# Attention output computed transposed, with fp32 values as the stationary operand and the probabilities scaled beforehand

## The diff under test

The values stay fp32, straight from their tile, and are now the stationary operand (128 partitions by 64 columns); the transposed fp32 probabilities are the moving operand, 256 columns at a time. Two head groups of one half write partitions 0 to 63 and 64 to 127 of one bank, so that the output comes out transposed; the transposes of the output are gone. As scaling per token can no longer be done on that output, GpSimd scales each head's probabilities before they are transposed. The row sums come from the accumulator output of the exponentials. The fp16 split, its remainder and the division of the output are removed. Three of the four copies of transposed probabilities move from ScalarE to VectorE. The null logit leaves the score instruction, and a small minimum per half is added. Several tiles get a second buffer, semaphores are kept per group, every engine has a new order, and a batch is now spread over four steps (19 steps in all, against 17).

```diff
-        kvs = sb("kvs", [128, NH + 2 * D])
-        vaug = sb("vaug", [128, 2, D + 1], F16)
+        kvs = sb("kvs", [128, 2, NH + 2 * D])
...
-        qT = sb("qT", [128, PAIRS, T])
-        kT = sb("kT", [128, T])
+        qT = sb("qT", [128, 2, PAIRS, T])
+        kT = sb("kT", [128, 2, T])
+        nnt = sb("nnt", [128, NH])
         nnl = sb("nnl", [128, 2, NH])
         ssb = sb("ssb", [128, HGS, HG, T])
-        nm = sb("nm", [128, NH])
+        mx = sb("mx", [128, NH])
+        nm = sb("nm", [128, 2, NH])
         pnd = sb("pnd", [128, NH])
         pn = sb("pn", [128, 2, NH])
-        pr = sb("pr", [128, 2, HG, T])
-        pTh = sb("pTh", [128, 2, HG, T], F16)
-        pTl = sb("pTl", [128, 2, HG, T], F16)
-        den = sb("den", [128, HG])
+        pr = sb("pr", [128, HGS, HG, T])
+        pT = sb("pT", [128, HGS, HG * T])
+        rsum = sb("rsum", [128, 2, NH])
+        den = sb("den", [128, NH])
         rden = sb("rden", [128, 2, NH])
-        on = sb("on", [128, NH, D])
         an = sb("an", [128, NH])
-        oT = sb("oT", [128, PAIRS, T])
+        oT = sb("oT", [128, 2, PAIRS, T])
         anT = sb("anT", [NH, T])
...
-            SB, PTB, OB, MB, XB = (bk[0], bk[1]), bk[2], bk[3], bk[4], bk[5]
+            SB, PTB, PB, MB, XB = (bk[0], bk[1]), bk[2], bk[3], bk[4], bk[5]
...
             def probs_T(m, g):
                 if not live(m):
                     return
-                pe.wait_ge(c_exp, 4 * m + g + 1)
-                if later(m) or g >= 1:
-                    pe.wait_ge(e_pl, 4 * m + g)
+                pe.wait_ge(e_pn[g], m + 1)
+                if g >= 1:
+                    pe.wait_ge(c_pT[g - 1], m + 1)
+                elif later(m):
+                    pe.wait_ge(c_pT[3], m)
                 for i in range(HG):
-                    last = tr(PTB[:, i * T:(i + 1) * T], pr[:, g % 2, i, :], ident)
-                last.then_inc(t_pT, 1)
-            def values(m, g):
-                if not live(m):
-                    return
-                pe.wait_ge(e_pl, 4 * m + g + 1)
-                if g == 0:
-                    pe.wait_ge(g_v, 2 * m + 2)
-                if later(m) or g >= 1:
-                    pe.wait_ge(e_on, 4 * m + g)
-                for i in range(HG):
-                    o = OB[:, i * (D + 1):(i + 1) * (D + 1)]
-                    mm(o, pTh[:, g % 2, i, :], vaug[:, 0, :], start=True, stop=False)
-                    mm(o, pTh[:, g % 2, i, :], vaug[:, 1, :], start=False, stop=False)
-                    last = mm(o, pTl[:, g % 2, i, :], vaug[:, 0, :], start=False, stop=True)
-                last.then_inc(t_av, 1)
+                    last = tr(PTB[:, i * T:(i + 1) * T], pr[:, g, i, :], ident)
+                last.then_inc(t_pT[g], 1)
+            def values(m, half):
+                if not live(m):
+                    return
+                pe.wait_ge(c_pT[2 * half], m + 1)
+                pe.wait_ge(c_pT[2 * half + 1], m + 1)
+                if half == 1:
+                    pe.wait_ge(c_oT[0], m + 1)
+                elif later(m):
+                    pe.wait_ge(c_anT, m)
+                else:
+                    pe.wait_ge(one["a_xnT"], NG)
+                for w in range(0, HG * T, 256):
+                    for r in range(2):
+                        last = mm(XB[D * r:D * r + D, w:w + 256], kvs[:, m % 2, NH + D:], pT[:, 2 * half + r, w:w + 256],
+                                  start=True, stop=True)
+                last.then_inc(t_av[half], 1)
...
-            def outputs_T(m, half):
-                if not live(m):
-                    return
-                pe.wait_ge(e_on, 4 * m + 2 * half + 2)
-                if half == 1:
-                    pe.wait_ge(c_oT, 2 * m + 1)
-                elif later(m):
+            def null_weights_T(m):
+                if not live(m):
+                    return
+                pe.wait_ge(g_an, m + 1)
+                pe.wait_ge(c_oT[1], m + 1)
+                tr(XB[0:NH, 0:T], an[:], ident).then_inc(t_anT, 1)
+            def project(m):
+                if not live(m):
+                    return
+                pe.wait_ge(c_oT[0], m + 1)
+                pe.wait_ge(c_oT[1], m + 1)
+                pe.wait_ge(c_anT, m + 1)
+                if later(m):
                     pe.wait_ge(c_out, m)
-                for c in range(4 * half, 4 * half + 4):
-                    last = tr(XB[:, (c % 4) * T:(c % 4 + 1) * T], on[:, 2 * c:2 * c + 2, :].rearrange("p h d -> p (h d)"),
-                              ident)
-                last.then_inc(t_oT, 1)
-            def null_weights_T(m):
-                if not live(m):
-                    return
-                if live(m + 2):
-                    pe.wait_ge(c_kv, m + 3)
                 else:
-                    pe.wait_ge(c_kT, B)
-                pe.wait_ge(g_an, m + 1)
-                tr(MB[0:NH, 256:256 + T], an[:], ident).then_inc(t_anT, 1)
-            def project(m):
-                if not live(m):
-                    return
-                pe.wait_ge(c_oT, 2 * m + 2)
-                pe.wait_ge(c_anT, m + 1)
+                    pe.wait_ge(one["v_nvw"], 1)
                 for c in range(PAIRS):
-                    mm(XB[:, 0:H], oT[:, c, :], wo[:, c, :], start=(c == 0), stop=False)
-                mm(XB[:, 0:H], anT[:], nvw[:], start=False, stop=True).then_inc(t_out, 1)
+                    mm(PB[:, 0:H], oT[:, m % 2, c, :], wo[:, c, :], start=(c == 0), stop=False)
+                mm(PB[:, 0:H], anT[:], nvw[:], start=False, stop=True).then_inc(t_out, 1)
             def null_value():
-                pe.wait_ge(one["a_xnT"], NG)
+                pe.wait_ge(one["a_xnT"], NG - 1)
                 pe.wait_ge(one["g_nvblk"], 1)
                 pe.wait_ge(one["a_wo"], 2)
                 for c in range(PAIRS):
-                    last = mm(XB[0:NH, 0:H], nvblk[:, c, :], wo[:, c, :], start=(c == 0), stop=(c == PAIRS - 1))
+                    last = mm(PB[0:NH, 0:H], nvblk[:, c, :], wo[:, c, :], start=(c == 0), stop=(c == PAIRS - 1))
                 last.then_inc(one["p_nvw"], 1)
             def step(n):
-                p, x = n - 1, n + 1
-                outputs_T(p, 0)
-                queries(x, 0)
-                probs_T(n, 0)
-                values(p, 3)
-                queries(x, 1)
-                keys_values(x)
-                outputs_T(p, 1)
-                null_weights_T(p)
-                probs_T(n, 1)
-                values(n, 0)
-                if live(p):
-                    project(p)
-                else:
-                    null_value()
-                queries_T(x, 0)
-                keys_T(x)
-                probs_T(n, 2)
-                values(n, 1)
-                scores(x, 0)
-                queries_T(x, 1)
-                values(n, 2)
-                probs_T(n, 3)
-                scores(x, 1)
+                probs_T(n - 2, 1)
+                null_weights_T(n - 3)
+                scores(n - 1, 0)
+                queries(n, 0)
+                queries(n, 1)
+                probs_T(n - 2, 2)
+                values(n - 2, 0)
+                probs_T(n - 2, 3)
+                scores(n - 1, 1)
+                keys_values(n)
+                values(n - 2, 1)
+                probs_T(n - 1, 0)
+                project(n - 3)
+                queries_T(n, 0)
+                queries_T(n, 1)
+                keys_T(n)
...
             def exps(m, g):
                 if not live(m):
                     return
-                act.wait_ge(e_s, 4 * m + g + 1)
-                if later(m) or g >= 2:
-                    act.wait_ge(t_pT, 4 * m + g - 1)
+                act.wait_ge(e_nm[g // 2], m + 1)
+                if later(m):
+                    act.wait_ge(t_pT[g], m)
                 for i in range(HG):
-                    last = fn(pr[:, g % 2, i, :], ssb[:, g, i, :], ACT.Exp, scale=-1.0,
-                              bias=nm[:, HG * g + i:HG * g + i + 1])
-                last.then_inc(c_exp, 1)
+                    h = HG * g + i
+                    last = fn(pr[:, g, i, :], ssb[:, g, i, :], ACT.Exp, scale=-1.0, bias=nm[:, m % 2, h:h + 1],
+                              accum_out=rsum[:, m % 2, h:h + 1])
+                last.then_inc(c_exp[g], 1)
             def null_probs(m, half):
                 if not live(m):
                     return
-                act.wait_ge(g_pnd, 2 * m + half + 1)
+                act.wait_ge(g_pnd[half], m + 1)
+                if older(m):
+                    act.wait_ge(g_an, m - 1)
                 hs = slice(8 * half, 8 * half + 8)
-                fn(pn[:, m % 2, hs], pnd[:, hs], ACT.Exp).then_inc(c_pn, 1)
+                fn(pn[:, m % 2, hs], pnd[:, hs], ACT.Exp).then_inc(c_pn[half], 1)
             def probs_T(m, g):
                 if not live(m):
                     return
-                act.wait_ge(t_pT, 4 * m + g + 1)
-                fn(pTh[:, g % 2].rearrange("p i t -> p (i t)"), PTB[:], ACT.Copy).then_inc(c_pT, 1)
```

(288 more changed lines are left out.)

159 lines of the change are left out of this document (67 added, 92 removed).

## The program it belongs to

```python
# x: (16, 128, 128); 16 heads of 64; the keys and values are shared by all heads
xn = ln(x, g_norm)
q = l2norm(xn @ Wq) * q_scale                 # 16 heads
k, v = split(xn @ Wkv)                        # one head; a null key and a null value are put in front
k = l2norm(concat(null_k, k)) * k_scale
sim = einsum('bhid,bjd->bhij', q, k) * 8 + attn_bias, causal and masked
attn = softmax(sim, axis=-1)
out = einsum('bhij,bjd->bhid', attn, v)       # (16 heads, 128, 64)
return ln(out.reshape(b, n, 1024) @ Wout, g_out)
```

## The kernel as it stood

| | |
|---|---|
| time, three runs | 373.54 us (367.73 to 377.31) |
| the profiled execution: its own time | 371.61 us |
| its span | 369.8 us |
| busy, share of the span | PE 85%, PE weight loads 62%, DVE 76%, ACT 60%, POOL 18% |
| chain that ended last, by engine | PE 49%, DVE 20%, ACT 18%, issue 9% |
| the 12 value matmuls of one head group, 203.08 to 203.61 us | 0.53 us |
| weight loads of four 128x128 fp32 transposes | 0.42 us |
| last exponentials of the last batch begin; span ends | 352.70 us; 369.8 us |
| granted TensorE clock, share of full speed, 120 to 216 us; 312 to 344 us | 1.00; 0.93 |

### Its profile

The page is one execution under the profiler, slowest core; times in us unless marked ns, Lnnn a source line. Parts: engine busy times, 40 slices in busy tenths (PEclk is TensorE's granted clock), DMA queues, the critical chain, the costliest instruction groups (busy, mean ns, idle before and its releaser), DMA issues.

```text
span 369.8 us, 8075 instructions
## 1 busy us (share of the span) xinstructions
PE 314.7 (85%) x2653; PEld 230.5 (62%) x2653; DVE 282.3 (76%) x1176; ACT 223.3 (60%) x653; POOL 66.5 (18%) x223
## 2 busy tenths in 40 slices
PE   5978999999777989789897898988989898978861
PEld 4824645557345767577675676757677676757751
DVE  2696697979759789797797977969696886969640
ACT  2323312212757768787787877868687685868541
POOL 0040201112100121221222212221121212111122
PEclk9996999999999999999999999989898998989886
DMA  6904000000000000000000000000000000000000
GB/s 182 250 7 118 0 0 0 2 1 3 0 0 2 3 7 3 11 0 10 9 1 9 3 9 8 3 9 2 9 2 8 10 2 8 2 7 4 9 7 8
DMA packets 12545, 6.68 MB, mean 18 GB/s; under 512 B 3494, under 2 KB 12222, under 8 KB 12504
## 3 DMA queue, kind: packets, MB, share of 16 engines
q1 hardware_dynamic: 12504, 6.17, 6.4%
HBM read 5.10 MB, written 1.06 MB: 17 GB/s over the span
## 4 chain that ended last, share of the span: by engine, by line
PE 49%; DVE 20%; ACT 18%; issue 9%; DMA 1%; SPq 1%; POOL 0%; POOLq 0%; DVEq 0%; ACTq 0%
DVE ssb L1093 8%; PE bk L525 7%; PE bk L434 5%; PE bq L470 5%; PE bq L358 5%; ACT pTh L735 4%; ACT pr L719 4%; PE bk L337 4%; ACT q L741 4%; PE bk L503 4%; PE bk L446 3%; PE bk L340 3%; PE bq L484 3%; ACT qT L788 3%; PE bk L429 2%
## 5 line engine op out<-in xcount | busy, mean ns | idle before, releaser
L1093 DVE CUSTOM_DVE_ANT_0 ssb<-bk,bias,nnl 128x128 f32<-128x128 f32 x256 | 74.4, 345 | 15.7 <-PE bk L434 15.6
L719 ACT ACTIVATE pr<-ssb,nm 128x128 f32<-128x128 f32 x256 | 81.1, 393 | 0.0
L1103 DVE TENSOR_TENSOR pTl<-bk,pTh 128x512 f16<-128x512 f32 x64 | 43.8, 684 | 3.4 <-ACT pTh L735 3.2
L446 PE MATMUL bk<-const,pr 128*128 128x128 f32 x256 | 41.5, 287 | 0.9 <-ACT pr L719 0.9
L735 ACT ACTIVATE pTh<-bk 128x512 f16<-128x512 f32 x64 | 37.9, 592 | 2.9 <-PE bk L446 2.9
L756 ACT ACTIVATE oT<-bk 128x512 f32<-128x512 f32 x32 | 19.2, 601 | 32.6 <-PE bk L503 32.5
L434 PE MATMUL bk<-kT,qT 64*128 64x128 f32 x512 | 38.5, 292 | 0.0
L446 PEld LDWEIGHTS bk<-const,pr 128*128 128x128 f32 x256 | 29.8, 147 | 13.4 <-issue 10.8
L470 PE MATMUL bq<-wq,xT 128*128 128x512 f32 x64 | 37.9, 680 | 0.0
L434 PEld LDWEIGHTS bk<-kT,qT 64*128 64x128 f32 x512 | 32.1, 192 | 7.3 <-issue 7.3
L675 ACT ACTIVATE gs<-bk 128x512 f32<-128x512 f32 x20 | 11.8, 594 | 40.0 <-PE bk L337 40.0
(11 more groups left out here) (220 smaller groups left out, 646.7 us busy)
## 6 DMA issues: line engine op xcount, KB each, us to landing
xa<-in_x SPq DMA_DIRECT2D x4, 256.0 KB, 4.4
biasr<-relbias_scratch SPq DMA_DIRECT2D x4, 256.0 KB, 4.0
out<-ores SPq DMA_DIRECT2D x16, 64.0 KB, 1.6
wq<-in_L_cond_Wq SPq DMA_DIRECT2D x1, 512.0 KB, 4.2
wo<-in_L_cond_Wout SPq DMA_DIRECT2D x1, 512.0 KB, 5.2
rows<-in_p_rows SPq DMA_DIRECT2D x1, 304.0 KB, 5.6
wg<-in_L_cond_w_gate SPq DMA_DIRECT2D x1, 256.0 KB
wu<-in_L_cond_w_up SPq DMA_DIRECT2D x1, 256.0 KB
```

The source lines that it names most:

```text
L446: last = tr(PTB[:, i * T:(i + 1) * T], pr[:, g % 2, i, :], ident)
L719: last = fn(pr[:, g % 2, i, :], ssb[:, g, i, :], ACT.Exp, scale=-1.0, bias=nm[:, HG * g + i:HG * g + i + 1])
L1093: last = v.tensor_tensor_reduce(ssb[:, g, i, :], SB[g % 2][:, i * T:(i + 1) * T], bias[:, h, :], 1.0, nnl[:, 0, h:h + 1], ALU.add, ALU.min ...
L1103: v.tensor_tensor(pTl[:, g % 2].rearrange("p i t -> p (i t)"), PTB[:], pTh[:, g % 2].rearrange("p i t -> p (i t)"), ALU.subtract).then_inc ...
```

## A guess before measuring

The busiest engine's load and loose coupling between in-order engines were taken to bound the kernel, with relief mostly VectorE's. 373.5 - 18 (1.1 us times 16 batches) + 5 for filling and drain gave about 360 us, range 342 to 383 us.

## On the chip

The edit cost 3.5% of the run time.

The kernel after takes 382.86 us (median of four runs, 381.69 to 384.94), beside 373.11 us for the kernel before on the same chip: a ratio of 1.035, with a 95% interval of 1.020 to 1.050. It is slower. Medians are of all executions, but every ratio and its interval compare only executions of the undisturbed, fast state, so a ratio can differ by up to one per cent from the quotient of the medians beside it. The profiled execution's span is 379.9 us, 10.1 us more than before.

A forecast was written before the change was run, and what follows sets the result against it.

The forecast's parts named there:

- The step that failed: GpSimd (POOL): 16 scalings add 7.2 us a batch, total below 11 us; the deeper pipeline hides 1.8 us latency per group.
- The price of the same step: GpSimd's scaling of probabilities: 16 per batch at about 0.45 us each, 7.2 us, or 1.8 us per group.
- The relief of the other engines: Mostly VectorE: loses 4.4 us of remainders and divisions, gains three copies and two minima, net 2.1 us less a batch.
- The accumulator reads of ScalarE: ScalarE's 16 exponentials: 0.1 to 0.19 us per read, 1.6 to 3.0 us a batch, against 1.8 us of copies lost.
- The value matmuls on TensorE: TensorE: 16 passes of 256 columns cost 3.5 us one after another, half if overlapped; about 2.1 us of old matmuls go.
- The baseline of the sum: Steady stretch before the change: a batch takes 16.0 us, eight in 128 us; expected about 14.9 us after.
- the 18: Steady stretch: expected gain of 1.1 us per batch, times 16, or 18 us.
- Filling and drain: Start and end of the kernel: two more steps lengthen them by about 5 us.
- The way to the other side: ScalarE reads at full 0.19 us, TensorE column halves serial: batch 16.1 us, time 383 us; slower by over 2% 0.18.

## Afterwards

### Why the prediction was wrong

**The main cause.** GpSimd's scaling of the probabilities sets the pace of the kernel after. Four operations per group of heads take 2.34 us, and three of the four groups stand on the chain of waits that closes once per batch, 7.0 of its 15.56 us. With the scalings cut to one of 128 columns each and nothing else changed, the batch fell to 13.2 us and the kernel to 342.6 us, 0.912 of the kernel before (0.903 to 0.921), where the kernel after stands at 1.035 of it (1.020 to 1.050). With the same scaling moved to VectorE the kernel took 394.1 us, 1.064 of the kernel before (1.054 to 1.075): there it stands in the queue of the engine that also adds the bias to the scores and makes the reciprocals.

**The step that failed.** The prediction said that GpSimd would stay below 11 us of work per batch and that its latency of 1.8 us per group is hidden by the deeper pipeline. The work was nearly right (11.9 us busy in a batch of 15.56); the conclusion was not: nothing hid the latency. GpSimd, busy 77% of the batch, is in the ring itself, since its small operations stand behind the scalings and other engines wait for them. The chain of waits after shows it: the scaling of one group, four small operations of GpSimd, the null exponential on ScalarE, sum and reciprocal on VectorE, the next scaling, the transposes and the projection on TensorE. Spreading a batch over more steps did not take these groups off the chain.

**The price of the same step.** The scaling was priced at 0.45 us, from a TENSOR_TENSOR on 128x128 elements of GpSimd. The TENSOR_SCALAR with a per-partition scalar took 0.60 us, 9.4 us instead of 7.2 a batch; on a single column it still took 0.28 us. The ring magnifies the error. With the 1.8 us a group that were put, its three groups would be 1.6 us shorter and the batch about 13.9 us, which over 16 batches is near the 360 us of the forecast. That is an estimate from the chain of the kernel after, and no run has that price: the latency would still not be hidden, but it would have cost little. The price should have been looked for per instruction form and size: the trace before had GpSimd's TENSOR_TENSOR with a broadcast operand on 128x512 elements at 1.04 us. Written in that form, one instruction for four heads, the same scaling took 1.04 us a group and the kernel 362.9 us, 0.979 of the kernel before (0.967 to 0.991). The Trainium skill, "GPSIMD Engine Reference", section "Engine selection", says that on GpSimd operations with two inputs are about twice as slow as on VectorE, while one input is "roughly line-rate". By that, the scaling with a per-partition scalar, counted as one input, would be the form to take. These traces do not bear it out: its four instructions took 2.34 us for 512 columns on GpSimd and 0.88 us on VectorE, and the two-input form took 1.04 us on GpSimd in one instruction. The measurement decides.

**The relief of the other engines was priced nearly rightly and stayed unused.** VectorE was to lose 2.1 us a batch. Its three copies took 0.69 us each, where about 0.65 was put, and over six whole batches it was busy 11.4 us a batch, against 13.0 us before. That is 1.6 us less. Two of its small operations got longer, by 0.24 us together, and the three copies cost 0.1 us more than put; the remaining 0.1 us is not traced further. The relief became idle time.

**The accumulator reads of ScalarE** were put at 0.1 to 0.19 us each. An exponential with its read starts 0.385 us after the one before, without it 0.289 us, so the price is 0.1 us, 1.5 us a batch. It costs no time: with the reads removed the kernel took 386.8 us, 1.032 of the kernel before (1.021 to 1.044), and a batch still 15.6 us.

**The value matmuls on TensorE** were bounded by one after another and two at a time. Eight passes of 256 columns took 1.08 us, 0.13 us a pass, where a pass of 512 columns took 0.44 us. One after another at that pace eight would take 1.76 us, so the two column halves overlap for the most part, and all sixteen passes cost 2.1 us a batch, like the fp16 ones that they replace. The transposes of the output, 0.9 us, are saved. TensorE was relieved, by 0.5 us of busy time a batch (12.9 against 13.4), and waits.

**The baseline of the sum.** The prediction took 16.0 us a batch. At the full granted clock it was 15.3 us; the 16.0 contain stretches at a clock of 0.92 to 0.95, in which TensorE was busy 28 of 32 us. The expected 14.9 us thus hid a smaller gain, of 0.4 us at equal clock. What came was a loss of 0.25 us at equal clock, and the 1.4 us that did come in place of the 18 go with the lower clock before, at which the batches there took 0.7 us longer.

**Filling and drain** were put at 5 us and cost 11.5: the first scores come 3.8 us later, and the end comes 7.7 us later after the last scores.

At the start, the first transposes of the queries began at 99.60 us in both kernels. Before, the scores followed at 101.3 us, and the projection of the null value came later and took 1.9 us at a granted clock of 1.00. After, it stands directly before the first scores and took 3.4 of the 3.8 us, as the clock was 0.52 from 99.6 to 105.1 us. TensorE had been idle for 4.06 us just before, against 1.66 us in the kernel before, which had matmuls for the biases there that now run ahead of the queries. Putting the null value's matmuls behind the second step freed the first scores and delayed the second batch instead, and the kernel took 392.2 us, 1.036 of the kernel before (1.018 to 1.055), so nothing was gained. Whether filling the idle 4.06 us would bring the clock back was not run.

At the end, with the scaling cut to one column the drain was 2.1 us longer than before instead of 7.7; of the 5.6 us between them, 2.3 are one scaling on the chain and 2.9 are matmuls that ran at a clock of 0.59 instead of 1.00. What the drain has lost with full columns and with one alike is the last projection. It waited 3.7 us while the batch before it was normalised, as the copy of its null weights stood behind that work in ScalarE's queue, and then took 4.5 us at a clock of 0.50. The kernel before had this last projection split by hand: four of its eight head pairs were projected ahead of the last wait, and only 1.6 us stood behind it. The change dropped this split, and the diff shown leaves that out. It was not put back in a run.

**The way to the other side** was named with the right time, 383 us, but for the wrong reason, so that the agreement is luck: it let ScalarE's reads and TensorE's passes grow, to a batch of 16.1 us. Neither did harm, and a batch took 15.56 us.

### What to carry to other kernels

Work moved to an idle engine is free only if nothing that the others wait for stands behind it in that engine's queue: follow the ring of waits through the new engine, with its time per group, before adding up busy shares. Price an operation from a row of the same instruction, operands and size, and where there are several small ones on GpSimd, ask first for one large instruction. Filling and drain need a look of their own: what an engine did just before, what clock it got, and what hand-made ordering of the first and last batch the change gives up. When a relief of two busy engines brings nothing, look at the engine whose share rose.

### What the runs showed of the hardware

- GpSimd's TENSOR_SCALAR took 0.58 us from start to start on 128 columns and 0.26 us on one. So most of 0.26 us of each does not depend on the number of columns. One TENSOR_TENSOR with a broadcast operand took 1.04 us for 512 columns.
- A VectorE operation with two SBUF inputs on 17 columns took 0.96 us instead of 0.19 when it began 0.11 us after GpSimd's 1.04 us TENSOR_TENSOR, and ended 0.03 us after it; beside the scalings in four instructions it took 0.28 us in the mean. The Trainium skill, "GPSIMD Engine Reference", section "Specifications", says that the two engines share SBUF interfaces and contend where a VectorE instruction has two SBUF inputs; the row agrees. VectorE's copy of 512 columns out of PSUM did not change (0.684 and 0.686 us with the two forms on GpSimd).
- Two fp32 matmuls whose stationary operands have 64 columns and whose outputs go to the two halves of the partitions overlapped: 1.08 us for eight passes of 256 columns, where a pass of 512 columns at full width took 0.44 us.
- The granted clock differed at the same place: from 100 to 110 us it was 0.75 in the kernel after, where TensorE had been busy 5.9 of the 10 us before that, and 1.00 in the kernel before, where it had been busy 8.3. It also differed in the middle, and the other way: 1.00 after from 152 to 312 us, and 0.92 to 0.95 before from 216 to 344 us, with TensorE busy 26 and 28 of 32 us. At 0.50, the lower of its two levels, 16 projection passes took 3.7 us, and 1.8 us at 1.00.
